# Routed experts: rows of the weights two to a partition, tables read for two blocks at once, weights requested one expert ahead of the last landing

### Which function is being tuned?

```python
def _mlp(x, gw, uw, dw):
    return jax.nn.silu(x @ gw.T) * (x @ uw.T) @ dw.T
x = hidden_states.reshape(B * S, H)
rw = _route(x, gate_w, gate_bias)
expert_out = jax.vmap(lambda gw_, uw_, dw_: _mlp(x, gw_, uw_, dw_))(Wg, Wu, Wd)
routed = jnp.einsum('eth,te->th', expert_out, rw)
shared = _mlp(x, Sg, Su, Sd)
```

### What was edited?

Each partition now holds two neighbouring rows of an expert's weight matrix in one contiguous piece (row 2p and 2p+1 instead of p and p+128, or p and p+88), and the transposes of the gathered rows and of hC take every other column to match. The table values are read for two blocks at once on VectorE and ScalarE; the order of the other operations stays that of one block at a time. The SyncE queue waits for the landing of an expert's weights only after it has requested the next one's.

```diff
@@ -56,7 +56,7 @@
 HGROUPS = (NHALF + P - 1) // P
 HR_SHIFT = 6
 COPY_AHEAD = 2
-GROUP = 1
+GROUP = 2
 ROWS = T + P
 RW = D + E0
 YB = TOPK
@@ -577,15 +577,15 @@
                              nB[:, g * tiles:(g + 1) * tiles, :]).then_inc(b_st, 16)
 
             def load_expert(e, q):
-                sp.dma_start(wgu[:, NSH + q, :, :], A["wgu"][e].rearrange("(c p) n -> p c n", p=P)).then_inc(w_ld[q], 16)
-                sp.dma_start(wdn[:, NSH + q, :, :], A["wdn"][e].rearrange("(c p) n -> p c n", p=IC)).then_inc(w_ld[q], 16)
+                sp.dma_start(wgu[:, NSH + q, :, :], A["wgu"][e].rearrange("(p c) n -> p c n", c=DC)).then_inc(w_ld[q], 16)
+                sp.dma_start(wdn[:, NSH + q, :, :], A["wdn"][e].rearrange("(p c) n -> p c n", c=2)).then_inc(w_ld[q], 16)
 
             for q in range(WSLOT):
                 sp.wait_ge(s_gu, 2 * q + 1)
                 load_expert(q, q)
 
 
-            for q in range(WSLOT):
+            for q in range(WSLOT - 1):
                 sp.wait_ge(w_ld[q], 32)
                 sp.sem_inc(w_ready, 1)
             sp.wait_ge(b_er, 1)
@@ -594,8 +594,11 @@
                     done = sp.value_load(done_row[0:1, bass.ds((i - 1) * WSLOT + q, 1)], min_val=NEARLY, max_val=NEARLY + NBLK)
                     sp.wait_ge(c_dn, done)
                     load_expert(i * WSLOT + q, q)
-                    sp.wait_ge(w_ld[q], 32 * i + 32)
+                    last = (q - 1) % WSLOT
+                    sp.wait_ge(w_ld[last], 32 * i if q == 0 else 32 * i + 32)
                     sp.sem_inc(w_ready, 1)
+            sp.wait_ge(w_ld[WSLOT - 1], 32 * E0 // WSLOT)
+            sp.sem_inc(w_ready, 1)
 
 
             sp.wait_ge(b_idx, 1)
@@ -1117,21 +1120,16 @@
 
                 if inside(j):
                     second = table(act, slot_row[:, HALVES - 1, :], j, GROUP, NSH, NSH + WSLOT - 1)
-                    for a in range(GROUP):
+                for a in range(GROUP):
+                    if inside(j + a):
                         c_gate(j + a, n + a)
-                if inside(j - GROUP):
-                    c_y_out(j - GROUP, i, n - GROUP)
-                for a in range(GROUP):
-                    c_copy_xT(j + 2 + a, n + a)
-                if inside(j - GROUP):
-                    for a in range(1, GROUP):
-                        c_y_out(j - GROUP + a, i, n - GROUP + a)
-                if inside(j):
-                    for a in range(GROUP):
+                    if inside(j + a - 1):
+                        c_y_out(j + a - 1, i, n + a - 1)
+                    c_copy_xT(j + a + 2, n + a)
+                    if inside(j + a):
                         second_dn(second[a], i, n + a)
-                if inside(j - GROUP):
-                    for a in range(GROUP):
-                        store_y(j - GROUP + a, n - GROUP + a)
+                    if inside(j + a - 1):
+                        store_y(j + a - 1, n + a - 1)
 
             act.wait_ge(s_gu, 2 * NEARLY)
             c_copy_xT(0, 0)
@@ -1403,7 +1401,7 @@
 
             def transpose_rows(slot, bank, at=0):
                 for c in range(DC):
-                    last = pe.transpose(ps[:, bank, at + c * P:at + (c + 1) * P], xg[:, slot, c * P:(c + 1) * P], ident[:])
+                    last = pe.transpose(ps[:, bank, at + c * P:at + (c + 1) * P], xg[:, slot, c:D:DC], ident[:])
                 return last
 
             def transpose_h(slot, bank, at=0):
@@ -1512,6 +1510,11 @@
                 if j < NRUN:
                     slots[j] = pe.value_load(slot_row[0:1, 0, j:j + 1], min_val=NSH, max_val=NSH + WSLOT - 1)
 
+            def transpose_every_other(slot, bank):
+                for c in range(2):
+                    last = pe.transpose(ps[0:IC, bank, c * P:(c + 1) * P], hC[:, slot, c:I0:2], ident[:])
+                return last
+
             def c_transpose(b):
                 if b >= NRUN:
                     return
@@ -1545,24 +1548,19 @@
 
                 pe.wait_ge(c_h, m + 1)
                 after(pe, c_hT, m - 1)
-                transpose_h(m % 2, 4 + m % 2).then_inc(c_th, 1)
-
-            def c_group(j):
-
-                blocks_of = range(j, j + GROUP)
+                transpose_every_other(m % 2, 4 + m % 2).then_inc(c_th, 1)
+
+            def c_step(j):
+
                 if j < NRUN:
-                    for b in blocks_of:
-                        if b > 0:
-                            c_up(b)
-                        load_slot(b + 2)
+                    if j > 0:
+                        c_up(j)
+                    load_slot(j + 2)
                 if j > 0:
-                    for b in blocks_of:
-                        c_down(b - GROUP)
+                    c_down(j - 1)
                 if j < NRUN:
-                    for b in blocks_of:
-                        c_transpose(b + 2)
-                    for b in blocks_of:
-                        c_transpose_h(b)
+                    c_transpose(j + 2)
+                    c_transpose_h(j)
 
             pe.wait_ge(b_idx, 1)
             for j in range(2):
@@ -1578,8 +1576,8 @@
             s_down(last_early, last_early % 2)
             pe.wait_ge(s_hT, NEARLY)
             pe.wait_ge(s_y, NEARLY)
-            for j in range(0, NRUN + GROUP, GROUP):
-                c_group(j)
+            for j in range(NRUN + 1):
+                c_step(j)
 
             def l_up(n, f):
                 if n == 0:
@@ -2253,20 +2251,19 @@
 
             def c_group(j, i, n):
 
-                experts = table(dve, exp_row, HALVES * j, GROUP * HALVES, 1, E0)
+                if inside(j):
+                    experts = table(dve, exp_row, HALVES * j, GROUP * HALVES, 1, E0)
                 if inside(j + COPY_AHEAD):
                     second = table(dve, slot_row[:, HALVES - 1, :], j + COPY_AHEAD, GROUP, NSH, NSH + WSLOT - 1)
                 for a in range(GROUP):
-                    c_weights(experts[HALVES * a:HALVES * (a + 1)], j + a, i, n + a)
-                for a in range(GROUP):
-                    c_product(j + a, n + a)
-                if inside(j + COPY_AHEAD):
-                    for a in range(GROUP):
+                    if inside(j + a):
+                        c_weights(experts[HALVES * a:HALVES * (a + 1)], j + a, i, n + a)
+                        c_product(j + a, n + a)
+                    if inside(j + a + COPY_AHEAD):
                         dve.wait_ge(c_gu, j + a + 1)
                         second_gu(second[a], i, n + a + COPY_AHEAD)
-                for a in range(GROUP):
                     c_copy_hT(j + a, n + a)
-                if isinstance(j, int) and 2 <= j < 2 + 2 * ZERO_PIECES and j % 2 == 0:
+                if isinstance(j, int) and 2 <= j < 2 + 2 * ZERO_PIECES:
                     clear(j // 2 - 1)
 
             def clear(n):
```

### What does the profiler show before the change?

One profiled execution on the slowest core, in us unless ns is written; L12 is line 12 of the kernel. 1 busy time (PEld: TensorE's weight loads), 2 busy tenths in 40 slices (PEclk: granted clock), 3 DMA queues, 4 the chain that ended last, 5 costly groups with the idle time before them and its releaser, 6 DMA issues. The chain is left out here.

```text
span 1400.6 us, 33099 instructions
## 1 busy us (share of the span) xinstructions
PE 1274.3 (91%) x9060; PEld 921.4 (66%) x9062; DVE 911.4 (65%) x2392; ACT 753.4 (54%) x1930; POOL 492.7 (35%) x549
## 2 busy tenths in 40 slices
PE   5999889999999999999568898889988899999998
PEld 3887655544544444455355676777766899999997
DVE  7879836554555555555457777777776677676666
ACT  2444545554555555555145788877775444444443
POOL 1012443323333333231677766777541111111110
PEclk9999989999999999999868999999998999999999
DMA  4022215666656555652433122122210000000000
GB/s 113 0 87 83 62 44 149 195 186 186 194 178 197 180 151 148 192 176 80 134 120 95 50 71 71 56 61 61 70 53 9 16 16 16 15 15 15 0 8 16
DMA packets 99463, 125.00 MB, mean 89 GB/s; under 512 B 28595, under 2 KB 84371, under 8 KB 99347
## 3 DMA queue, kind: packets, MB, share of 16 engines
q1 hardware_dynamic: 62339, 59.05, 14.8%
q0 software_dynamic: 13968, 43.53, 10.5%
q10 hardware_dynamic: 23040, 20.98, 4.7%
HBM read 95.58 MB, written 27.95 MB: 88 GB/s over the span
## 5 line engine op out<-in xcount | busy, mean ns | idle before, releaser
L768 POOL DMA_INDIRECT xg<-n_rows,idx x160 | 152.7, 954 | 301.5 <-PE ps L1406 198.7
L1315 PE MATMUL ps<-wgu,xT 128*64 x640 | 225.8, 476 | 2.0 <-DVE wguB L2233 2.0
L1315 PE MATMUL ps<-wguB,xT 128*64 128x352 f32 x640 | 225.9, 476 | 0.0
L1315 PE MATMUL ps<-wdn,hT 88*64 (+1 forms) x768 | 198.0, 384 | 5.0 <-ACT hT L1149 2.4
L1193 ACT ACTIVATE pD<-ps,nmx 128x333 f32<-128x333 f32 x256 | 139.1, 546 | 78.1 <-DVE nmx L2420 68.6
L2420 DVE TENSOR_REDUCE nmx<-ps 128x1 f32<-128x333 f32 x256 | 126.2, 497 | 82.1 <-PE ps L1315 81.2
L1315 PEld LDWEIGHTS ps<-wdn,hT 88*64 88x64 f32 (+1 forms) x768 | 112.1, 147 | 86.6 <-issue 46.2
L1680 PE MATMUL ps<-ident,pD 128*128 128x128 f32 x768 | 134.2, 286 | 36.3 <-DVE pT L2426 33.9
L1315 PE MATMUL ps<-wdnB,hT 88*64 88x256 f32 x640 | 165.4, 381 | 0.0
L2240 DVE TENSOR_SCALAR wS<-xg 64x1 f32 x320 | 47.2, 147 | 172.5 <-issue 167.1
L797 POOL DMA_INDIRECT yg<-y_rows,slotG x128 | 123.5, 965 | 79.5 <-DMA y_rows<-yC 26.2
(11 more groups left out here) (323 smaller groups left out, 3342.7 us busy)
## 6 DMA issues: line engine op xcount, KB each, us to landing
wgu<-in_wgu SPq DMA_DIRECT2D x64, 352.0 KB
y_rows<-yC ACTq DMA_DIRECT2D x160, 128.0 KB, 2.4
wdn<-in_wdn SPq DMA_DIRECT2D x64, 176.0 KB
xg<-n_rows,idx POOLq DMA_INDIRECT x160
kraw<-in_kD SPq DMA_DIRECT2D x8, 308.0 KB, 2.8
x<-in_x SPq DMA_DIRECT2D x4, 512.0 KB, 4.6
n_rows<-nB SPq DMA_DIRECT2D x4, 512.0 KB, 4.1
yg<-y_rows,slotG POOLq DMA_INDIRECT x128, 5.1
```

What stands on the lines that cost most here:

```text
L768: pool.indirect_dma_start(out=xg[:, b % XS, :], out_offset=None, in_=n1_rows, in_offset=bass.IndirectOffsetOnAxis(ap=idx[:, b:b + 1], axis ...
L1315: return pe.matmul(o, lhsT, rhs, start=start, stop=stop, **kw)
```

### What were the times without the change?

| | |
|---|---|
| median of 3 runs | 1402.63 us (1400.59 to 1403.85) |
| the profiled execution | 1402.39 us, its span 1400.6 us, mean granted clock 0.967 |
| TensorE busy over the span | 1274.3 us (91%) |
| VectorE, ScalarE, GpSimd busy | 911.4, 753.4, 492.7 us |
| TensorE, VectorE, ScalarE busy from 400 to 500 us | 98.61, 51.78, 53.74 us |
| DMA share in that stretch, rate | 0.62, 184 GB/s |
| queue of the SyncE transfers, 300 to 660 us | 20900 packets, 24.97 MB, 24.3% of 16 engines |
| copy of the gate and up weights, ScalarE's copy of the down weights | 524 ns, 622 ns, 160 each |

### Did it help?

Slower: a run takes 0.73% more time than it did.

The kernel became slower: 1411.39 us against 1400.50 us (medians of 10 runs each), ratio 1.0073, 95% interval 1.0061 to 1.0085. The profiled execution took 1411.46 us, its span 1409.7 us, 9.1 us over the span before, at a mean granted clock of 0.968 (0.967 before). The forecast of 1397 us was wrong in direction, though the time lies inside its range.

The account below looks back on a forecast made before the run. TensorE, busy 98.6 of 100 us in the routed experts, was taken as the bound, with VectorE's product hC nearly tight. Sum: 1402.6 - 6 (hC waits) + 2 (first blocks) - 2 (weights) = 1397 us, range 1387 to 1416 us.

Parts of the forecast that it names:

- the range's slow side: Routed experts: six table values cost more than three, so hC comes later; half of that cost gives 1411 us, range end 1416.
- The transposes read columns two apart; I take their loads at the old length.: TensorE's transposes in the routed experts: weight loads of every other column assumed no longer than before, so no term.
- possible addition to the slow case: Routed experts: dearer loads of every other column would add in every block to the 1427 us case; no size given.
- I take half, about 6 us, off: Routed experts: TensorE's waits for hC, about 13 us over the stage; the second block of each pair is freed.
- the first block of a pair would lose little: Routed experts, table reading: three more values mostly share a read's fixed cost; 80 pairs at about 0.03 us, 2 us.
- The strongest way to slower: Routed experts: six values cost their full 0.43 us more, delaying hC; 80 stalls of 0.4 us, about 1427 us.
- VectorE and ScalarE could be taken together, and the routed stage alone be looked at: The change acts on the routed experts; VectorE and ScalarE matter only where they make TensorE wait; no separate size.
- The weights, forecast at 2 us: Routed experts, gathers waiting for weights: larger packets and earlier requests give 0 to 3 us, say 2.

### Why was the prediction wrong?

The kernel before took 1400.5 us, the changed one 1411.4 us, and 1397 us had been forecast. The main cause of the outcome is the transposes' read of every other column. With these reads made contiguous again and all else of the change kept (columns and weight rows then no longer match, the work is the same), the kernel took 1400.05 us, 11.3 us less; with the old layout throughout it took 1401.08 us, 10.3 us less. The change was expected to gain. The measured time lies inside the stated range of 1387 to 1416 us by chance: the range's slow side was meant for a dearer table reading, which at half its price gave 1411 us, and that did not happen.

- The step that failed: "The transposes read columns two apart; I take their loads at the old length." The median load of 128 columns of the gathered rows took 202 ns instead of 142. In a stage where TensorE is busy 98.6 of 100 us that lies on the path: the shortest block went from 2.79 to 2.86 us, and 0.07 us times 160 blocks is 11 us. In the profiles the stage was 8 to 9 us longer with the strided reads than without (one delay of 4.2 us left out); the load's waits for the gated product were 3 to 5 us shorter with them. The load of every other column was named as a possible addition to the slow case, but it had neither a price nor a chance of its own. The loads of the gated product hC grew as well (median 123 to 162 ns), but from their transposes to the next block it took 0.31 us against 0.32: there the time stayed hidden. The Trainium skill, page "SBUF — State Buffer", section "Door 1: The DMA port swizzle", says that consecutive accesses within a 16-byte line run at full bandwidth, so that fp32 can be strided for free up to 4 values. This trace does not agree for TensorE's weight loads: a stride of two fp32 values made them 1.42 times as long (202 over 142 ns), and the measurement decides.
- "I take half, about 6 us, off", for TensorE's waits for late products hC: the mechanism was half right, and that its size agrees with a measured gain is luck. One reading for two blocks did free the second block: the weight load starts within 0.08 us of the end of hC in 58 of 80 second blocks before and in 1 with the tables paired. But in the first blocks the waits grew, and the load's wait for hC over the stage went from 10.5 us only to 9.4 us with both tables paired and to 7.2 us with VectorE's alone; it was 9.6 and 11.9 us in the two other kernels with both paired and contiguous transposes. With the tables paired on VectorE alone the kernel took 1393.4 us against 1400.6 us, 7.1 us less, so the pairing there does gain. About 3 us of that are such waits; its profiled stage also lacks a single delay of 4.2 us that the profile before has. Where the rest of the gain arises stays open.
- That the first block of a pair would lose little by reading six values instead of three was right: one wait of VectorE for its table values took 1.10 us on average over the stage, before 1.08 us. The strongest way to slower rested on this cost (up to 0.43 us in 80 pairs) and did not happen.
- That VectorE and ScalarE could be taken together, and the routed stage alone be looked at, was wrong. With the tables paired on ScalarE alone the kernel took 1406.2 us against 1400.6 us, 5.6 us more. In its profile only the attention part grew, which the change does not touch: 366.5 us instead of 361.1. There ScalarE's wait at its loop's turn grew from 2.2 to 2.7 us, with two transfers of instructions in it instead of one; TensorE ran dry for 1 us and then ran at half its clock for three. That gives back what VectorE's pairing brings: with both the kernel took 1401.4 us against 1400.9 us.
- The weights, forecast at 2 us: the gathers' wait for them did fall, over the whole stage from 37.9 to 11.8 us, and the one delay of TensorE behind it (a 4.2 us longer block) was gone. But it was gone as well in the profile with the tables paired and the old requests, where the gathers waited 40.1 us, so it may come and go between executions. The earlier requests by themselves show nothing: with the tables paired and the old layout the kernel took 1401.1 us with them and 1401.4 us without. The packed transfers with the earlier requests and contiguous transposes gave 1400.05 us; that is no measurable gain either.

The terms as measured, one kernel against another, added up: 1400.5 - 7 (VectorE's tables) + 5.6 (ScalarE's tables) + 10.3 (strided transposes) = 1409.4 us, against 1411.4 us. The remaining 2 us are within the scatter: the kernel before ranged from 1394 to 1408 us. One thing does not fit well: the layout alone cost only 5.8 us. Its packed transfers may take away the delay of 4.2 us behind the weights; that was not tried without the strided reads and with the old requests and tables.

### What carries over to other kernels?

Where TensorE has no slack, a layout that saves descriptors but makes a weight load strided is paid in every block: price the load from the engine's rows first, since transfers off the path have nothing to give back. Make one change for each engine and not for all that share a table, and compare the lengths of the parts of the program that were not changed: here a change to ScalarE's table reading was paid for 200 us later, at the turn of another loop. A gain that can be seen in its stage and not in the total has been given back somewhere, and first and last starts of one operation per part find where. And when a measured gain agrees with the forecast, look whether the wait that was to shrink did: here TensorE's waits fell by a fraction of it.

### What did the runs show of the hardware?

- A weight load of 128 fp32 columns took 142 ns contiguous and 202 ns at a stride of two values; one of 88 columns 123 and 162 ns. The Trainium skill, page "TensorE: Matmul & The Clock Gate", section "LDWEIGHTS (loading the stationary operand)", gives the number of columns over 1.2 in ns, 107 ns for 128; here the contiguous load takes 142 ns, and the stride counts too.
- Reading six table values into registers took VectorE hardly longer than reading three, in the same number of reads (waits of 1.10 and 1.08 us on average over the stage).
- The turn of ScalarE's loop in the attention part cost 1.8 to 2.2 us in the three profiles with its tables read for one block, and 2.6 to 2.8 us in the five with two; the trace has one transfer of instructions of 8 KB within the wait in the three and two, one after the other, in the five. Half a us to 0.9 us more of waiting went with 2.7 and 3.8 us more at the two turns, as TensorE's clock fell to half behind the gap; how much of that is the clock and how much the gap was not parted.
